# Layer-0 attention by two pairs of heads: other places for ring uses, denominators, turns and projections

### Which function is being tuned?

```python
def _L0_attn_ref(x, gamma, w_q, w_kv, null_kv, q_scale, k_scale, w_out):   # x is normalised once already
    xn = (x - mu) * jax.lax.rsqrt(var + LN_EPS) * gamma
    q = heads(xn @ w_q); k, v = split(xn @ w_kv)                 # 16 heads of 64
    k = jnp.concatenate([nk, k], axis=2); v = jnp.concatenate([nv, v], axis=2)   # 2 null keys a head
    q = _l2norm(q) * q_scale
    k = _l2norm(k) * k_scale
    sim = jnp.einsum('bhid,bhjd->bhij', q, k) * ATTN_SCALE + dist * slopes
    sim = jnp.where(causal_mask[None, None], neg, sim)
    attn = jax.nn.softmax(sim, axis=-1)
    out = jnp.einsum('bhij,bhjd->bhid', attn, v)
    return out.transpose(0, 2, 1, 3).reshape(b, n, HEADS * DIM_HEAD) @ w_out
# layer 0: s = _L0_attn_ref(xn, ...); g = silu(expert of the largest logit); x = x + s * g
```

### Which lines change?

The ring uses of the fourth to eighth unit and the last two turns of queries and keys move between rounds. `turn_back` moves ahead to the first pair and no longer waits for the copy of the denominators; `turn_comb` and `comb_out` move from the second pair to the third; the denominators are made in two parts, `root_sums` behind the first pair and `shares` behind the second. The output projections move from four pairs to the last two, two to a pair. Sums of squares move, and the seeds go from the eighth pair to the seventh. `ranks1` goes behind the fourth pair's turns, and the null scores of those steps one pair later.

```diff
@@ -79,8 +79,8 @@
 
 RING_USES = {
     0: ([("unit", 8, 1)], [("unit", 10, 1), ("qk", 0, 1)], [("qk", 1, 1), ("unit", 0, 2), ("qk", 2, 1)]),
-    1: ([("qk", 3, 1)], [("unit", 1, 2), ("qk", 4, 1)], [("unit", 2, 2), ("qk", 5, 1), ("unit", 3, 2), ("qk", 6, 1)]),
-    2: ([("unit", 4, 2)], [("qk", 7, 1), ("unit", 5, 2)], [("unit", 6, 2), ("unit", 7, 2)]),
+    1: ([("qk", 3, 1)], [("unit", 1, 2), ("qk", 4, 1)], [("unit", 2, 2), ("qk", 5, 1)]),
+    2: ([("unit", 3, 2)], [("qk", 6, 1), ("unit", 4, 2)], [("qk", 7, 1), ("unit", 5, 2), ("unit", 6, 2), ("unit", 7, 2)]),
     3: ([("unit", 9, 1)], [("unit", 11, 1)], [])}
 NFOUR = NPAIR // 2
 
@@ -324,7 +324,7 @@
 
         def null_at(b):
 
-            return 4 if isinstance(b, int) and (b == 0 or b in RANK_STEP) else 3
+            return 4 if isinstance(b, int) and b == 0 else 5 if isinstance(b, int) and b in RANK_STEP else 3
 
         def ring_use(b, use):
 
@@ -1425,7 +1425,6 @@
 
             def turn_back(b, p):
                 pe.wait_ge(S["yT_evac"], b + 1)
-                pe.wait_ge(S["comb_evac"], b + 2)
                 for t in range(2):
                     mm = pe.transpose(MISC[:, N + t * D:N + (t + 1) * D], OT[p][:, 0, t * P:(t + 1) * P], ident)
                 mm.then_inc(S["y_turned"], 1)
@@ -1453,10 +1452,10 @@
                             pe.wait_ge(S[f"xa_in{p}"], (i + 1) * 16)
                         ring_in(use, ring_bank(b, use), b, (p + use[2]) % 2)
 
-                first = null_at(b) + 1 if before else NPAIR
-
                 def behind_turns(c):
-                    if c == 1 and before and not flushed:
+                    if c == 0 and before and not (isinstance(b, int) and b < 2):
+                        turn_back(b - 2, p)
+                    if c == 2 and before and not flushed:
                         turn_comb(b - 1)
                     if isinstance(b, int) and b == 0 and c == 3:
 
@@ -1471,28 +1470,24 @@
                         if isinstance(b, int) and b == 0:
                             pe.wait_ge(S["rank_evac"], 1)
                         null_scores(1 - p)
-                    if c >= first:
-                        if c == first and more:
-                            pe.wait_ge(S["sn_step"], b * 3 + 4)
-                        project(b - 1, 1 - p, c - first)
-                        if c == NPAIR - 1 and first > 4:
-                            project(b - 1, 1 - p, 3)
+                    if c == NPAIR - 2 and before and more:
+                        pe.wait_ge(S["sn_step"], b * 3 + 4)
+                    if c >= NPAIR - 2 and before:
+                        for half in (2 * c - 2 * NPAIR + 4, 2 * c - 2 * NPAIR + 5):
+                            project(b - 1, 1 - p, half)
 
                 for d in range(NFOUR):
                     ring(d, 0)
                     turn_p(b, 2 * d)
                     behind_turns(2 * d)
                     ring(d, 1)
+                    turn_p(b, 2 * d + 1)
+                    behind_turns(2 * d + 1)
                     if g is not None and d == 1:
                         pe.wait_ge(S["comb_evac"], b)
                         pe.wait_ge(S["y_evac"], b - 1)
                         ranks1(g, MISC)
-                    turn_p(b, 2 * d + 1)
-                    behind_turns(2 * d + 1)
                     ring(d, 2)
-                    if d == 0 and before and not (isinstance(b, int) and b < 2):
-                        turn_back(b - 2, p)
-
                     if d + 1 < NFOUR:
                         for c in (2 * d + 2, 2 * d + 3):
                             pe.wait_ge(S["pt_evac"], b * 16 + (2 * c - 2))
@@ -2046,6 +2041,10 @@
                                 nsn[:, p].rearrange("p (h n) -> p h n", n=2), ALU.subtract).then_inc(S["nsub_done"], 1)
 
             def denominators(b, p):
+                root_sums(b, p)
+                shares(b)
+
+            def root_sums(b, p):
                 v.wait_ge(S["pn_done"], b + 1)
                 v.tensor_reduce(dsum, pn.rearrange("p (h n) -> p h n", n=2), AX.X, ALU.add).then_inc(S["den_step"], 1)
                 v.wait_ge(S["den_step"], b * 2 + 1)
@@ -2053,6 +2052,8 @@
                 v.tensor_tensor(dsum, dsum, den[:, p], ALU.add).then_inc(S["den_step"], 1)
                 v.wait_ge(S["den_step"], b * 2 + 2)
                 v.reciprocal(comb[:, :, 2 * H:3 * H], dsum.rearrange("p (t h) -> p t h", t=2)).then_inc(S["rd1_done"], 1)
+
+            def shares(b):
                 v.wait_ge(S["rd1_done"], b + 1)
                 for t in range(2):
                     ins = v.tensor_tensor(comb[:, t, 0:2 * H].rearrange("p (h n) -> p h n", n=2),
@@ -2104,9 +2105,13 @@
                         tables(v, link, 0, (c - 2,))
                     if c == NPAIR - 2:
                         null_sub(b, p)
+                    if x1 and c == 0:
+                        norm_rows(x1 - 1)
                     if more == 2:
                         for i in SUMS.get(c, ()):
                             sums(b + 2, i)
+                    if c == 6 and more == 2:
+                        seeds(b + 2)
                     if routing and c == 0:
                         first_logits()
                     turned(b, c)
@@ -2124,20 +2129,23 @@
                             blocks(v, link, 0, CNT0[:, 0:8], T // BLK, (c - 1,))
                         if c in (3, 4):
                             rows(v, link, c - 1)
+                    if c == 0 and before and not (isinstance(b, int) and b < 2):
+                        y_back(b - 2)
                     if c == 0 and before and not flushed:
-                        denominators(b - 1, 1 - p)
+                        root_sums(b - 1, 1 - p)
                     if c == 1 and before and not flushed:
+                        shares(b - 1)
+                    if c == 2 and before and not flushed:
                         comb_out(b - 1)
                     if c == 3 and isinstance(b, int) and b in RANK_STEP:
                         tile_ranks(v, link, RANK_STEP[b], MISC)
                     if c == null_at(b) and more:
                         null_scores(b + 1, 1 - p)
-                    if c == 7 and more == 2:
-                        seeds(b + 2)
+                    if c == 5 and more == 2:
+                        sums(b + 2, 4)
+                        sums(b + 2, 5)
                     if isinstance(b, int) and c == 2 and b in (FB + 3, FB + 8):
                         make_mask(v, link, 8 if b == FB + 3 else 4)
-                    if x1 and c == 0:
-                        norm_rows(x1 - 1)
                     if x1 and c == 5 and b in RANK_STEP:
                         positions(v, link, RANK_STEP[b])
                     if isinstance(b, int) and b == FB + 1 and c == 5:
@@ -2152,8 +2160,6 @@
                 for d in range(NFOUR):
                     pair(2 * d)
                     pair(2 * d + 1)
-                    if d == 0 and before and not (isinstance(b, int) and b < 2):
-                        y_back(b - 2)
                     if d == NFOUR - 1 and before:
                         yT_out(b - 1, 1 - p)
 
@@ -2164,7 +2170,7 @@
                         rows_max(b + 1, 1 - p, 0)
                         rows_max(b + 1, 1 - p, 1)
 
-            SUMS = {2: (0,), 3: (1,), 4: (2, 3), 5: (4,), 6: (5, 6), 7: (7,)}
+            SUMS = {2: (0,), 4: (1, 2), 5: (3,), 6: (6, 7)}
             sums(1, 0)
             second_norm(v, 16, 4, 2)
             sums(1, 1)
```

### Where does the old version spend its time?

The page is one execution under the profiler, slowest core; times in us unless marked ns, Lnnn a source line. Parts: engine busy times, 40 slices in busy tenths (PEclk is TensorE's granted clock), DMA queues, the critical chain, the costliest instruction groups (busy, mean ns, idle before and its releaser), DMA issues.

```text
span 1064.5 us, 21196 instructions
## 1 busy us (share of the span) xinstructions
PE 955.9 (90%) x6330; PEld 703.2 (66%) x6330; DVE 707.0 (66%) x2589; ACT 635.0 (60%) x1945; POOL 650.0 (61%) x803
## 2 busy tenths in 40 slices
PE   5799889999989978999999999899888899999975
PEld 2575456666559876666665665556566788899965
DVE  6988776886773334868778778677876473445634
ACT  4467766666754457677766766657665564344442
POOL 4663778788755444666676578777745751455550
PEclk9899999999999999999999999999999999999997
DMA  9300102202426782033030230303213025778758
GB/s 298 69 6 6 41 26 67 67 26 63 93 90 185 215 238 73 6 74 75 11 64 19 51 70 26 71 19 81 56 48 84 29 84 132 223 230 232 218 173 237
DMA packets 95442, 103.17 MB, mean 97 GB/s; under 512 B 10095, under 2 KB 83030, under 8 KB 95088
## 3 DMA queue, kind: packets, MB, share of 16 engines
q1 hardware_dynamic: 88752, 89.36, 32.5%
q0 software_dynamic: 6592, 12.65, 3.4%
HBM read 77.54 MB, written 23.50 MB: 95 GB/s over the span
## 4 chain that ended last, share of the span: by engine, by line
PE 50%; DVE 15%; ACT 10%; issue 9%; POOL 8%; DMA 4%; SPq 3%; DVEq 0%; POOLq 0%; ACTq 0%
PE bank L1345 11%; PE bank L821 7%; PE bank L832 7%; ACT arena L1762 6%; PE bank L1374 6%; PE bank L1422 4%; PE bank L1399 4%; PE bank L1387 4%; DVE arena L2032 3%; PE bank L1364 2%; DVE arena L2041 2%; ACT arena L1738 2%; POOL arena L1143 2%; DVE arena L2058 2%; DMA expert_out<-arena 2%
## 5 line engine op out<-in xcount | busy, mean ns | idle before, releaser
L1762 ACT ACTIVATE arena<-arena 128x128 f32<-128x128 f32 (+1 forms) x512 | 225.9, 443 | 114.8 <-DVE arena L2032 114.8
L2032 DVE CUSTOM_DVE_ANT_0 arena<-bank,arena 128x128 f32<-128x128 f32 (+1 forms) x512 | 178.3, 413 | 65.4 <-PE bank L1374 64.8
L1128 POOL TENSOR_TENSOR arena<-arena 128x512 f32<-128x512 f32 x128 | 133.2, 1045 | 144.3 <-ACT arena L1738 103.1
L1345 PE MATMUL bank<-arena 128*128 128x512 f32 x384 | 209.7, 639 | 6.0 <-ACT arena L1738 4.4
L1738 ACT ACTIVATE arena<-bank 128x512 f32<-128x512 f32 x192 | 112.9, 589 | 65.0 <-PE bank L1345 64.9
L2041 DVE COPY arena<-bank 128x384 f32<-128x384 f32 x256 | 130.9, 548 | 20.0 <-PE bank L1387 19.6
L1387 PEld LDWEIGHTS bank<-const,arena 128*128 128x128 f32 x768 | 89.2, 142 | 63.0 <-issue 34.4
L1143 POOL TENSOR_TENSOR arena<-arena 128x512 f32<-128x512 f32 x128 | 129.6, 1050 | 1.3
L782 POOL DMA_INDIRECT expert_out<-arena x71 | 71.3, 1005 | 90.7 <-DVE arena L921 42.8
L1387 PE MATMUL bank<-const,arena 128*128 128x128 f32 x768 | 113.5, 278 | 12.4 <-ACT arena L1762 12.2
L1932 DVE TENSOR_REDUCE arena<-arena 128x8 f32<-128x512 f32 x128 | 85.5, 680 | 53.9 <-POOL arena L1128 53.3
(11 more groups left out here) (304 smaller groups left out, 1662.0 us busy)
## 6 DMA issues: line engine op xcount, KB each, us to landing
arena<-in_wp SPq DMA_DIRECT2D x40, 514.0 KB, 3.6
arena<-recip_rows SPq DMA_DIRECT2D x30, 512.0 KB, 6.5
XN<-in_wp SPq DMA_DIRECT2D x24, 514.0 KB, 3.5
arena<-expert_rows SPq DMA_DIRECT2D x46, 129.0 KB
arena<-in_b SPq DMA_DIRECT2D x64, 64.0 KB, 3.6
arena<-expert_out SPq DMA_DIRECT2D x16, 256.0 KB, 4.9
expert_out<-fill SPq DMA_DIRECT2D x11, 338.6 KB
expert_rows<-fill SPq DMA_DIRECT2D x1, 2644.5 KB, 20.6
```

What stands on the lines that cost most here:

```text
L1128: pool.tensor_tensor(sq[:, i % 2], r, r, ALU.mult).then_inc(S["sq_done"], 1)
L1345: mm = pe.matmul(RING[bnk][:, :], xa[:, p, t * P:(t + 1) * P], wqkv[:, 512 * k:512 * k + 512], start=True, stop=True)
L1762: ins = act.activation(w, w, ACT.Exp, bias=nm[:, p, 16 * t + h:16 * t + h + 1], scale=-1.0, accum_out=den[:, p, 16 * t + h:16 * t + h + 1])
L2032: ins = v.tensor_tensor_reduce(out=SPb[:, c % 2, 384 * k + P * t:384 * k + P * t + n], in0=PAIRBANK[c % 2][k][:, P * t:P * t + n], in1=ali ...
```

### What were the times without the change?

| | |
|---|---|
| time, median of 3 runs | 1069.15 us (1067.98 to 1070.84) |
| profiled execution, its own time | 1066.35 us |
| its span | 1064.5 us |
| busy, share of the span: TensorE / its weight loads | 90% / 66% |
| VectorE / ScalarE / GpSimd | 66% / 60% / 61% |
| TensorE busy, 500 to 600 us | 93.82 us of 100 |
| GpSimd busy, 500 to 600 us | 68.66 us of 100 |

### What was predicted before the run?

TensorE was taken as the engine in demand in layer-0 attention's sixteen steps. Seven steps losing 18 to 20 us against eight lighter ones gaining 10 to 12 made about 7 us slower: 1076 us, range 1054 to 1092.

### Did it help?

New time over old: 1.0698, so slower.

| | before | after |
|---|---|---|
| median time | 1066.84 us (10 runs) | 1142.31 us (1138.33 to 1145.55, 10 runs) |
| ratio, 95% interval | | 1.0698 [1.0671, 1.0725] |
| profiled execution, its own time / span | 1066.35 / 1064.5 us | 1130.33 / 1128.5 us |

The kernel became 75 us slower.

The account below looks back on a forecast made before the run.

Parts of the forecast that it names:

- the side: Whole kernel: forecast about 7 us slower; chances slower 0.50, faster 0.36, same 0.14.
- the lighter steps: Eight layer-0 attention steps where GpSimd scatters no rows: moved ring uses cover most of the wait, gaining 10 to 12 us.
- The waits that the change takes away: TensorE's waits for null-key shares and normalised heads: at most 1.9 us gained a step, perhaps 15 us over fifteen.
- The wait ahead of the scaling: GpSimd's scaling waits for later reciprocals; 2.5 to 3 us pass on in seven row-scattering steps, losing 18 to 20 us.
- only change places: Output projections and turns on TensorE in layer-0 attention: merely reordered, with no cost or gain given.
- The strongest way to the other side: Scaling's wait falls into GpSimd's idle time in nearly all steps: 15 us kept, 1055 us; faster had chance 0.36.

### Why the prediction had the side right and the size wrong

The prediction said 7 us slower; it was 75. The main cause of the 75 us is the move of the denominators' turn and copy from the second pair of heads to the third. Put into the kernel before with nothing else but late output projections, it makes 1149.65 us out of 1076.69. Put back early in the changed kernel, with all else as changed, it makes 1092.49 us out of 1142.31. The mechanism was in the prediction: later denominators, later reciprocals, GpSimd waiting ahead of its scaling. What failed were the price of that wait, and the gain that the lighter steps were to bring.

- **The waits that the change takes away.** The prediction counted some 15 us for TensorE's waits for the denominators and for the normalised heads. They shrank, by 9.3 us (12.9 to 3.6) and 13.6 us (20.3 to 6.7); this held. But in the step of 190.1 us before, TensorE's two waits (1.07 and 0.83 us) were gone after the change, its next scores came 2.2 us sooner, and GpSimd's second square, which waits for a projection, 2.2 us sooner too; GpSimd then only waited longer for the reciprocals.
- **The wait ahead of the scaling, 2.5 to 3 us that go through in seven steps in which GpSimd also scatters rows.** This is the term that was mis-sized most. It was read from one late step, where GpSimd began its scaling about 2.8 us after the reciprocals were thought to land. The way from the copy to the scaling was put at 8.5 us; in the changed kernel, where GpSimd waited for the reciprocals, it took 9.6 to 10.8 us in every step but the last. In the early steps there was next to no slack: in four of the five GpSimd began its scaling 9.7 to 10.2 us behind the copy before the change, so any delay of the copy was a wait from its first microsecond. Measured, GpSimd waited 6.9 to 8.0 us in each of the five early steps, 4.8 to 6.3 us in each of the next seven, and 13.3 and 17.2 us in two at the end: 107.8 us in 15 waits, against 16.9 us in 4 before. Counted from one copy of the denominators to the next, four late steps with scattered rows took 5.7 us more each, and three of the four early ones 6.4 to 7.5 us more.
- **The lighter steps, without scattered rows, which were to gain 10 to 12 us in sum because the moved ring uses cover the wait.** None of them gained: from copy to copy every stretch but the last grew. Four late ones took 183.00 us instead of 170.62, and the early one 1.8 us more, from copy to copy. The cover was thought of for TensorE alone; but VectorE sums squares ahead of copying the turned probabilities, so GpSimd's wait came through to TensorE's scores, which waited 50.7 us for copies (1.9 before). The order of the work on GpSimd is part of the cause: with the reciprocals as late, but the scaling behind two more squares, the kernel took 1115.58 us, and TensorE's wait for copies was 1.3 us. About 27 of the 75 us came back so; the rest did not: the scaling then stood ahead of the later squares, for whose sums VectorE waited 83.1 us in all.
- **TensorE's clock, which had no term in the sum.** In the four early steps from 151 to 312 us before, 151 to 339 us after, which grew by 26.7 us, the granted clock fell from 1.00 to 0.93, and TensorE was busy 12.8 us longer, nearly half of the growth. Behind a stop of 4.79 us, which ended at 231.28, eight matmuls of the scores took 1.65 us where sixteen took 1.58 us before it: half the rate, and the granted clock from 231.28 to 235.20 us was 0.50, so the 1.2 GHz level instead of 2.4. Over the execution TensorE was busy 986.5 us for 955.9, of a span that grew by 64.0 us. The Trainium skill, "TensorE: Matmul & The Clock Gate", section "HAM oscillation — how this bites in real kernels", describes a loop whose matmuls start at the low clock behind each wait for a DMA; the trace agrees for long waits, here for VectorE, with 1.65 us for eight matmuls behind each of the early stops of 4.0 to 4.8 us.
- **Projections and turns "only change places".** With early denominators the changed kernel still took 27 us more than the kernel before (1092.49 for 1065.21), and 19 us more (1088.21 for 1069.46) with the turn back, its copy and the rows' statistics at their old places too. The late projections alone cost 0.6% (1076.69 for 1069.46 us). Of the ring uses, sums and seeds the runs tell only this: put back in the changed kernel, they made it 1149.11 us, no faster; while with early denominators and late projections the kernel that had them moved took 1088.21 us and the one that had not took 1076.69. These two differ besides in the places of the null scores and `ranks1`, so all of these together cost some 11 us where the reciprocals come early. Why they do stays open (in that kernel TensorE waits 24.6 us for probabilities and 24.4 us for the denominators, against 10.6 and 20.9).

The strongest way to the other side, GpSimd's idle time taking up the wait, happened in part at most. In the step of 190.1 us GpSimd's idle time lies ahead of the second square (3.88 us before, 3.90 after), and the wait for the reciprocals came behind it. In the late step of 452.62 us, without scattered rows, four idle times behind the scaling sum to 7.5 us before; steps of that kind lost 3.1 us each where the others lost 5.7.

### What carries over to other kernels?

Before moving the first link of a chain that goes through memory and back, measure in every kind of step how long the engine at its far end already waits or does not wait for it: zero idle time there can mean zero slack, not plenty. An engine that works in order passes such a wait on to whatever stands behind it in its list, so the price is found by following what each engine has queued behind the wait, up to the bounding engine. And where the bounding engine is TensorE, count a stop that comes back in every step for more than its own length: in four steps here each us of added idle time brought another 0.9 us (12.8 for 13.9) of slower matmuls.

### What did the runs show of the hardware that was not expected?

The stop behind which the clock falls need not be long, and its length alone does not tell. With the denominators turned early again, TensorE waited 2.0 to 2.3 us for them in six late steps. In the 6 us behind four of these stops the granted clock was 0.72; behind the other two, one of them the longest of the six, it was 1.00. What decides between them no run shows. Two of the stops, and the view by windows of what followed (the clock stands third from the end):

```profile
456.22 0.38 PE L1412 MATMUL bank<-const,arena 128*48 128x128 f32 x2 [2.15 <-DVE arena L2059]
...
591.03 0.38 PE L1412 MATMUL bank<-const,arena 128*48 128x128 f32 x2 [2.29 <-DVE arena L2059]
```

```profile
456.20:462.20 6.00, 5.98 (x35) 4.06 (x37) 1.94 (x8) 2.53 (x6) 1.04 (x1) 0.72 0.33 78
...
591.00:597.00 6.00, 5.86 (x49) 3.88 (x49) 3.61 (x17) 3.55 (x9) 1.04 (x1) 1.00 0.32 72
```

The way of 16 rows of reciprocals (16 KB) through memory and back over all partitions is long for its size: the write lands 1.4 us after its issue in the median, the two reads, which fill 512 KB each, 5.1 to 8.1 us after theirs, in the changed kernel's trace.
